# The inverse of the recurrent scan: doubled into U in 64 columns, and one 128-column product at the end

**Trace summary.** One profiled execution on the slowest core, in us unless ns is written; L12 is line 12 of the kernel. 1 busy time (PEld: TensorE's weight loads), 2 busy tenths in 40 slices (PEclk: granted clock), 3 DMA queues, 4 the chain that ended last, 5 costly groups with the idle time before them and its releaser, 6 DMA issues. The chain is left out here.

```text
span 3640.1 us, 49554 instructions
## 1 busy us (share of the span) xinstructions
PE 2962.6 (81%) x18386; PEld 1630.9 (45%) x18386; DVE 2789.4 (77%) x4796; ACT 1875.4 (52%) x2961; POOL 2071.7 (57%) x1116
## 2 busy tenths in 40 slices
PE   8968999657489748999999899998999989757733
PEld 3438888534367513344434443443434443334412
DVE  3566767666411129999999999999999999977688
ACT  2343333214211137677776777677776777524344
POOL 0024454312400116889999899998999989942100
PEclk8878788768599869999999999999999999988856
DMA  1000000000323243444444454444444444430000
GB/s 50 0 1 4 4 4 4 8 21 0 119 92 126 72 111 124 158 145 165 152 151 145 142 176 154 143 153 139 168 151 151 148 142 151 146 111 1 15 8 23
DMA packets 120570, 343.61 MB, mean 94 GB/s; under 512 B 14875, under 2 KB 45554, under 8 KB 119570
## 3 DMA queue, kind: packets, MB, share of 16 engines
q1 hardware_dynamic: 114450, 331.91, 27.3%
q0 software_dynamic: 3072, 6.00, 0.9%
q10 hardware_dynamic: 2816, 2.62, 0.2%
HBM read 328.21 MB, written 14.68 MB: 94 GB/s over the span
## 5 line engine op out<-in xcount | busy, mean ns | idle before, releaser
L2033 POOL TENSOR_TENSOR mb_h<-mb_h,mb_BC 128x1024 f32<-128x1024 f32 x512 | 1213.8, 2386 | 231.7 <-DVE mb_h L2320 229.7
L2320 DVE TENSOR_TENSOR_SCAN mb_h<-mb_dA,mb_bx 128x512 f32<-128x512 f32 x1024 | 1188.2, 1201 | 38.2 <-ACT mb_dA L2176 38.2
L2419 PE MATMUL mb_y<-mb_h,ident 128*128 128x512 f32 x2048 | 952.5, 608 | 92.8 <-POOL mb_h L2033 92.6
L2176 ACT ACTIVATE mb_dA<-mb_delta,mb_A 128x511 f32<-128x511 f32 x1024 | 660.9, 713 | 233.3 <-DVE mb_h L2320 215.1
L2316 DVE TENSOR_TENSOR mb_bx<-mb_du,mb_BC 128x512 f32<-128x512 f32 x1024 | 651.1, 682 | 23.0 <-DMA mb_BC<-mamba_BC 21.9
L2419 PEld LDWEIGHTS mb_y<-mb_h,ident 128*128 128x128 f32 x2048 | 379.1, 192 | 629.8 <-issue 413.4
L250 PE MATMUL mb_p<-mb_xT,mb_in_w 128*128 128x512 f32 x512 | 267.2, 671 | 75.9 <-ACT mb_sz L2092 69.9
L250 PE MATMUL mb_p<-mb_upad,mb_convd 128*128 128x512 f32 x512 | 225.0, 592 | 0.8 <-ACT mb_upad L2080 0.8
L250 PEld LDWEIGHTS mb_p<-mb_xT,mb_in_w 128*128 128x128 f32 x512 | 109.0, 217 | 226.5 <-issue 135.1
L1738 DVE TENSOR_TENSOR me_h<-me_s,me_p 128x320 f32<-128x320 f32 x64 | 31.2, 488 | 220.2 <-ACT me_s L1715 220.2
L1692 POOL DMA_INDIRECT me_y<-expert_results,slot x32 | 31.0, 968 | 258.1 <-DMA expert_results<-me_oe 248.7
(11 more groups left out here) (441 smaller groups left out, 5528.7 us busy)
## 6 DMA issues: line engine op xcount, KB each, us to landing
mb_BC<-mamba_BC SPq DMA_DIRECT2D x256, 1024.0 KB, 5.3
me_W<-in_L_ffn_W SPq DMA_DIRECT2D x24, 1024.0 KB, 9.6
mb_in_w<-in_L_attn_in_proj_w SPq DMA_DIRECT2D x4, 1024.0 KB, 5.0
mb_convd<-in_mamba_taps SPq DMA_DIRECT2D x4, 1024.0 KB, 7.1
expert_rows<-me_zero SPq DMA_DIRECT2D x1, 2560.0 KB, 10.3
x<-in_x SPq DMA_DIRECT2D x4, 512.0 KB, 5.4
me_xe<-expert_rows SPq DMA_DIRECT2D x8, 256.0 KB, 10.6
expert_results<-me_oe ACTq DMA_DIRECT2D x8, 256.0 KB, 7.6
```

Source lines behind the costliest of these rows:

```text
L2033: tt(hk, hk, buffer(k, it)[:, 1, :, :], ALU.mult).then_inc(*pos(f"hc_{k}{part}"))
L2176: i = av(dA[k % 2][:, c, s, 1:], delta[:, it % 2, mc, 1:], ACT.Exp, scale=A[:, MC * layer(it) + mc, n:n + 1])
L2320: nc.vector.tensor_tensor_scan(h[k % NBUF][:, c, s, :], dA[k % 2][:, c, s, :], bx[s][:, :], 0.0, ALU.mult, ALU.add).then_inc(*dvs(f"sc{s}_ ...
L2419: i = mm(ybank[c][:, :], m.ident[:, :], h[k % NBUF][:, c, s, :], start=False, stop=e == HALF - 1 and s == SU - 1)
```

**Old kernel.**

| what | value |
|---|---|
| time, median of 3 runs | 3636.67 us (3620.93 to 3638.96) |
| the profiled execution | 3641.87 us, its span 3640.1 us |
| mean granted TensorE clock of the span | 0.881 of full speed |
| first and last scan product (columns of `rs_p`) | 259.5 us and 693.2 us into the span, 16 tiles |
| TensorE busy from 259 to 694 us | 394.32 of 435 us |
| VectorE, ScalarE, GpSimd busy in the same stretch | 290.58, 160.59, 201.59 us |
| granted clock of the scan's stretches of 27 us | 0.75 to 0.84 |
| VectorE's add into X (line 889) | 320 times, median 291 ns |

**Computes.**

```python
def step(S, inp):
    rt, dt, kt, vt, at, bt = inp
    sa = jnp.einsum('bhij,bhj->bhi', S, at)
    S = S * dt[:, :, None, :] + sa[..., None] * bt[:, :, None, :] + vt[..., None] * kt[:, :, None, :]
    y = jnp.einsum('bhij,bhj->bhi', S, rt)
    return (S, y)
_, ys = jax.lax.scan(step, S0, (r_, decay, k_, v_, a_, b_))
```

**Patch.**

`PQ` gets a third part, and becomes `UPQ`: U is the transposed inverse itself, 64 columns wide. GpSimd makes its first term, identity plus the first power. Step 0 makes only the two squares. Steps 1 to 4 multiply U by Q into 64 columns of PSUM, and VectorE adds them to U. A new step 5 multiplies X once by U, 128 columns wide, and VectorE copies the product to X. ScalarE copies P and Q as before, and after step 3 it copies Q instead of P.

```diff
--- before.py
+++ after.py
@@ -691,7 +691,7 @@
         tm = sb("rs_tm", [P, 3, W2])
         vs = sb("rs_vs", [P, W2])
         Ac = [sb(f"rs_Ac{h}", [P, 2, 2, CH]) for h in range(H1)]
-        PQ = [sb(f"rs_PQ{h}", [P, 2, 2 * CH]) for h in range(H1)]
+        UPQ = [sb(f"rs_UPQ{h}", [P, 3, 2 * CH]) for h in range(H1)]
         A2 = [sb(f"rs_A{h}", [P, 4, 2, CH]) for h in range(H1)]
         X = [sb(f"rs_X{h}", [P, 2, N1]) for h in range(H1)]
         RT = sb("rs_RT", [P, DC, P])
@@ -707,11 +707,11 @@
         LAST = NL - 1
         signal = lambda name, steps: Steps(sem(f"rs_{name}"), steps, 1)
         each = lambda name: " ".join(f"{name}{h}" for h in heads) + " "
-        pe = signal("tensor", "tr " + each("lv") + each("q") + " ".join(f"n{h}{k}" for k in range(5) for h in heads) + " rp mn y1")
+        pe = signal("tensor", "tr " + each("lv") + each("q") + " ".join(f"n{h}{k}" for k in range(6) for h in heads) + " rp mn y1")
         dve = signal("vector", " ".join(f"ac{h}{l}" for h in heads for l in range(NL)) + " "
-                     + " ".join(f"x{h}{k}" for k in range(5) for h in heads) + " rp mt")
+                     + " ".join(f"x{h}{k}" for k in range(1, 6) for h in heads) + " rp mt")
         act = signal("scalar", "tm " + each("q") + " ".join(f"n{h}{k}" for k in range(4) for h in heads) + " nn")
-        pool = signal("pool", "vs " + each("xa") + each("bd"))
+        pool = signal("pool", "vs " + each("xa") + each("bd") + each("id"))
         dvf, acf = signal("vector_f", "cum dif"), signal("scalar_f", "ep em")
         dvc, dvb, pof = signal("vector_c", "clip"), signal("vector_b", "base end"), signal("pool_f", "left right")
         pes, dvs, acs = signal("tensor_s", "s0 s1 s2 s3 y"), signal("vector_s", "s0 s1 s2 s3 carry"), signal("scalar_s", "y")
@@ -764,6 +764,9 @@
                         po.wait_ge(*pe.at("y1", it - 1))
                         tt(full(A2[h]), Ac[h][:, :, :, :].rearrange("p x y (o t) -> p (x y) o t", o=1).broadcast_to([P, 4, 2, CH]),
                            m.parity[:, :, :].rearrange("p (o j) t -> p o j t", o=1).broadcast_to([P, 4, 2, CH]), ALU.mult).then_inc(*pool(f"bd{h}"))
+                    for h in heads:
+                        po.wait_ge(*pool.at(f"bd{h}", it))
+                        tt(UPQ[h][:, 0, :], A2[h][:, 0, :, :].rearrange("p x t -> p (x t)"), eye64[:, :], ALU.add).then_inc(*pool(f"id{h}"))
                     if it + 1 < NT:
                         factors(it + 1)
 
@@ -796,13 +799,13 @@
                         state_y(it - 1)
                     for h in heads:
                         a.wait_ge(*pe.at(f"q{h}", it))
-                        nc.scalar.activation(PQ[h][:, 1, :], bank[h][:, 2 * CH:4 * CH], ACT.Copy)
+                        nc.scalar.activation(UPQ[h][:, 2, :], bank[h][:, 4 * CH:6 * CH], ACT.Copy)
                         nc.scalar.activation(X[h][:, 1, :], bank[4 + h][:, N1:P], ACT.Copy).then_inc(*act(f"q{h}"))
                     for k in range(4):
                         for h in heads:
-                            n = 2 if k < 3 else 1
+                            first = 1 if k < 3 else 2
                             a.wait_ge(*pe.at(f"n{h}{k}", it))
-                            nc.scalar.activation(PQ[h][:, 0:n, :], bank[h][:, 0:2 * n * CH].rearrange("p (x t) -> p x t", x=n), ACT.Copy).then_inc(*act(f"n{h}{k}"))
+                            nc.scalar.activation(UPQ[h][:, first:, :], bank[h][:, 2 * first * CH:6 * CH].rearrange("p (x t) -> p x t", x=3 - first), ACT.Copy).then_inc(*act(f"n{h}{k}"))
                     a.wait_ge(*dve.at("mt", it))
                     for q in range(NCH):
                         i = nc.scalar.activation(NN[:, q, :, :], bank[q][:, 0:W2].rearrange("p (h x i) -> p h x i", h=DC, x=2)[:, :, 1, :], ACT.Copy)
@@ -883,10 +886,13 @@
                         carry(it - 1)
                     if following:
                         clip(it + 1)
-                    for k in range(5):
+                    for k in range(1, 5):
                         for h in heads:
                             v.wait_ge(*pe.at(f"n{h}{k}", it))
-                            nc.vector.tensor_tensor(X[h][:, :, :], bank[4 + h][:, 0:P].rearrange("p (x i) -> p x i", x=2), X[h][:, :, :], ALU.add).then_inc(*dve(f"x{h}{k}"))
+                            nc.vector.tensor_tensor(UPQ[h][:, 0, :], bank[4 + h][:, 0:2 * CH], UPQ[h][:, 0, :], ALU.add).then_inc(*dve(f"x{h}{k}"))
+                    for h in heads:
+                        v.wait_ge(*pe.at(f"n{h}5", it))
+                        nc.vector.tensor_copy(X[h][:, :, :], bank[4 + h][:, 0:P].rearrange("p (x i) -> p x i", x=2)).then_inc(*dve(f"x{h}5"))
                     v.wait_ge(*pe.at("rp", it))
                     v.wait_ge(*pes.at("y", it - 1))
                     for q in range(NCH // 2):
@@ -987,30 +993,35 @@
                         t.wait_ge(*dve.at(f"ac{h}{LAST}", it))
                         t.wait_ge(*pool.at(f"bd{h}", it))
                         for s in pairs:
-                            mm(bank[h][s, 2 * CH:4 * CH], power(h)[s, :], m.ident[s, s], start=True, stop=True)
+                            mm(bank[h][s, 4 * CH:6 * CH], power(h)[s, :], m.ident[s, s], start=True, stop=True)
                         for s in pairs:
                             i = mm(bank[4 + h][s, N1:P], chunks(h, KA)[s, :], vs[s, h * N1:(h + 1) * N1], start=True, stop=True)
                         i.then_inc(*pe(f"q{h}"))
-                    for k in range(5):
+                    for k in range(6):
                         for h in heads:
                             if k == 0:
                                 t.wait_ge(*act.at(f"q{h}", it))
-                                if h == 0:
-                                    t.wait_ge(*pool.at(f"xa{H1 - 1}", it))
+                            elif k < 5:
+                                t.wait_ge(*act.at(f"n{h}{k - 1}", it))
+                                t.wait_ge(*(dve.at(f"x{h}{k - 1}", it) if k > 1 else pool.at(f"id{h}", it)))
                             else:
-                                t.wait_ge(*act.at(f"n{h}{k - 1}", it))
-                                t.wait_ge(*dve.at(f"x{h}{k - 1}", it))
-                            Pk, Qk = (PQ[h][:, 0, :] if k else power(h)), PQ[h][:, 1, :]
+                                t.wait_ge(*dve.at(f"x{h}4", it))
+                                t.wait_ge(*pool.at(f"xa{h}", it))
+                            Uk, Qk = UPQ[h][:, 0, :], UPQ[h][:, 2, :]
+                            Pk = UPQ[h][:, 1, :] if k else power(h)
+                            if k < 4:
+                                for s in pairs:
+                                    mm(bank[h][s, 4 * CH:6 * CH], Pk[s, :], Qk[s, :], start=True, stop=True)
                             if k < 3:
                                 for s in pairs:
-                                    mm(bank[h][s, 2 * CH:4 * CH], Pk[s, :], Qk[s, :], start=True, stop=True)
-                            if k < 4:
-                                for s in pairs:
-                                    mm(bank[h][s, 0:2 * CH], Qk[s, :], Pk[s, :], start=True, stop=True)
+                                    i = mm(bank[h][s, 2 * CH:4 * CH], Qk[s, :], Pk[s, :], start=True, stop=True)
                             for s in pairs:
-                                i = mm(bank[4 + h][s, 0:P], Pk[s, :], X[h][s, :, :].rearrange("p x i -> p (x i)"), start=True, stop=True)
+                                if 0 < k < 5:
+                                    i = mm(bank[4 + h][s, 0:2 * CH], Qk[s, :], Uk[s, :], start=True, stop=True)
+                                elif k == 5:
+                                    i = mm(bank[4 + h][s, 0:P], Uk[s, :], X[h][s, :, :].rearrange("p x i -> p (x i)"), start=True, stop=True)
                             i.then_inc(*pe(f"n{h}{k}"))
-                    t.wait_ge(*dve.at(f"x{H1 - 1}4", it))
+                    t.wait_ge(*dve.at(f"x{H1 - 1}5", it))
                     for h in heads:
                         hp, po = half[h]
                         for q, s in enumerate(pairs):
```

**After the run.** Run time went down by 0.61%.

The changed kernel takes 3608.59 us (median of 9 runs, 3600.64 to 3618.27), the kernel before 3634.47 us beside it (median of 9 runs). The ratio is 0.9939, with a 95% interval of 0.9925 to 0.9953: some 22 us less, 17 to 27 us by the interval. (The ratio goes by all executions and is not the quotient of the two medians, which lie 26 us apart.) The profiled execution took 3618.27 us, with a span of 3616.5 us, and its mean granted clock was 0.888 where it had been 0.881.

A forecast was written before the change was run, and what follows sets the result against it. TensorE's gapless products were taken to bound the doubling: 1.8 us less per tile, with about 0.2 us given back to a new wait, net 1.6 us per tile, 26 us in all. Forecast 3610 us, between 3593 and 3629 us.

The forecast's parts named there:

- the engine that sets the pace: Doubling of the 16 scan tiles: TensorE, its products gapless, while VectorE's 0.29 us add ends and waits for the next product.
- The sum: Doubling of each scan tile: net 1.6 us less per tile, 26 us in all.
- 1.8 us less of products: TensorE in each tile's doubling, four heads at full clock: 4 x (1.10 - 0.44 - 0.22) us saved.
- the new wait: TensorE before step 5: head 0's product (0.30 us) and add (at most 0.29 us) outlast step 4's 0.45 us; about 0.2 us.
- the half-clock stretch: TensorE in the doubling: probably keeps its length, then covering step 1 instead of step 0's wide products; nothing more counted.
- The rest of a tile: Each tile outside the doubling: follows TensorE, so the net 1.6 us per tile carries through.
- GpSimd: hidden, as expected: GpSimd's new terms of U: 0.3 us each, ending near 459.6 us, before step 1 needs them, hardly delaying the factors.
- The rival with the slower time: New wait before step 5 adds a half-clock stretch per tile: 2.5 us, 40 us in all, 3651 us; slower by over 0.5%: 0.08.
- the present stretch: Half-clock stretch already in each tile, taken as about 5 us; another as long was to cost some 2.5 us.

**Why the prediction was right.**

The prediction gave 3610 us, between 3593 and 3629 us, and faster as the likeliest; 3608.59 us was measured, 0.9939 of the kernel before. It gave faster by over 0.5% a chance of 0.68; the interval of the ratio, 0.47% to 0.75% faster, reaches just below that line.

**Main cause: TensorE's columns.** In the doubling the products of four heads follow one another without a gap, and the kernel multiplied all 128 columns of X five times. The change does it once, and doubles 64 columns instead. With those products made 128 columns wide again, and nothing else put back, the kernel took 3632.07 us, 1.0008 of the kernel before: the gain was gone. With VectorE's adds made 128 columns wide again it stayed at 0.9921. Narrowing the product to half of X alone, in the kernel before, gave 0.9930. So the engine that sets the pace, and the amount, were read rightly.

**The sum: 1.6 us per tile expected, 1.63 us measured in the doubling (9.59 to 7.96 us).** Its terms were not each exact. At full clock I counted 1.8 us less of products. A 64-column product of one head takes 0.117 us rather than 0.11 in the changed kernel, so that 16 replaced products save 0.10 us each; step 0's, counted at its full-clock price, gives what step 5 takes. That makes 1.6 us. Less the new wait, the part of the doubling that does not depend on the clock fell by about 1.35 us (8.2 to 6.85 us). The other 0.3 us is the half-clock stretch, which I had taken to keep its length: by the granted clock, the doubling ran 2.85 us at the half clock before and 2.25 us after. Two errors of 0.2 to 0.3 us cancelled, so that the sum came out to 0.03 us is luck.

**The rest of a tile was to follow TensorE; up to the next tile's transposes it no longer did.** Before, the transposes of the next tile came straight behind TensorE's own products; after, they wait 0.62 us in the mean for ScalarE's copies into `rs_NN`, which follow VectorE's MT, the matrices of the state's steps. The list of waits of the changed kernel's TensorE has them as

```profile
PE rs_p L977 <- ACT rs_NN L811: 9.5, 13, 0.9
```

(us in total, times, longest), and that of the kernel before has no such wait. TensorE's last product in this stretch starts 0.8 us earlier than before (5.45 instead of 6.25 us behind the first product with X), with 1.1 instead of 3.0 us of the stretch at the half clock, and the transposes come only 0.2 us earlier. The tile still fell by 1.68 us, so that this cost nothing of the 1.63 us; it kept the better clock from giving more.

**The new wait: 0.2 us expected, 0.25 us measured.** It lies one place earlier than I put it: step 4 of four heads lasts 0.72 us for 0.47 us of products, because a head's product, its add and the hand-over take 0.70 us (the last head's products of steps 3 and 4 start at 476.38 and 477.08), and step 5 follows directly. I had put the product and the add at 0.59 us and the hand-over at nothing. Leaving out step 4 altogether shortened the doubling by 0.76 us, about its 0.47 us of products and the wait.

```profile
476.38 1.03 PE L1020 MATMUL rs_p<-rs_UPQ 64*64 64x64 f32 x20
```

**GpSimd: hidden, as expected, but with little to spare.** Its four terms (identity plus the first power, one for each head) took 1.9 us per tile in the mean, where I had estimated 1.2: 0.32 us each as a median, as estimated, but up to 0.77 us for those made while VectorE clipped the next tile's exponentials. They were ready before step 1 in all but one of the 16 tiles even so; there the last head's term came 0.36 us after the step's start, and TensorE waited for none of them in the doubling. What I overlooked is behind them: GpSimd's last factor for the next tile now ends 1.6 us after the first product with the finished X in the mean, instead of 0.55 us before it. The terms are the smaller part of that shift. With the wide products back and the terms in place the factor ended 0.1 us after that product; with half of X left unmultiplied in the kernel before, and no terms at all, it ended 1.67 us after it. So it is the shorter doubling above all that overtakes GpSimd. VectorE's first base factor, both of whose operands lie in SBUF, then takes 1.15 us in the mean instead of 0.41. At this length of the doubling that is hidden behind the products with X. With step 4 left out it was not: the doubling shrank by 0.76 us, the stretch behind it grew by 0.75 us, and the kernel took 0.9946 of the time before, no less than the changed one (the scan's granted clock fell too, from 0.83 to 0.77). I take it that the next gain in this doubling has to come with less or earlier work of GpSimd; no run had both a shorter doubling and an earlier GpSimd, so that is not shown.

The Trainium skill, "SBUF — State Buffer", section "SBUF: two separate sides", says that VectorE and GpSimd take one port pair as an exclusive lock for a whole instruction, and that a VectorE operation with two SBUF inputs is among those that need it. The traces agree: a 0.41 us product begun 0.24 us behind a GpSimd product lasted 2.57 us, while VectorE's 256 adds into U, with one operand in PSUM, never took more than 0.226 us.

**Why GpSimd makes the first term.** Given to VectorE instead, right behind its clip of the next tile's exponentials, the term met GpSimd's factors: it lasted up to 2.39 us, TensorE waited 15.0 us in the scan for the adds held up behind it, the doubling took 9.50 us instead of 7.96, and the kernel took 0.9993 of the time before. So where that term stands is worth about as much as the whole change.

**The rival with the slower time** (3651 us) was a further half-clock stretch brought in by the new wait. Its price took the present stretch to be about 5 us; the trace before has 10.7 us at the half clock in a tile, so that figure had no row behind it. It did not come with a wait of 0.25 us: the scan's granted clock rose from 0.80 to 0.83 in the mean. A half-clock stretch did come where the first term was moved to VectorE, after a pause of 1.73 us. The Trainium skill, "TensorE: Matmul & The Clock Gate", section "What's actually happening", says that the gate follows how busy the array has been. That trace agrees: full clock before the pause, products at twice the distance from the pause's end for 3 us.

What stays open is why the changed kernel's doubling had less of the half clock. It goes with TensorE's columns: with them put back the doubling had 2.9 us of it again, with VectorE's adds alone put back 2.4 us. But these are single executions, which part of a tile meets the half clock differs from tile to tile (0 to 3.7 us of the doubling in one of them), and no run shows how the columns bring it about.

**What to carry to other kernels.**

When a chain of doublings is bound by the columns of TensorE, apply the doubled matrix to itself in its own width and multiply the wide right-hand side once at the end; the added round costs its columns and what the path from product over add to the next product is longer than them (0.76 us here for 0.47 us of columns). Count how long the other engines' side work lasts beside the shortened part: here a further 0.76 us less in the doubling gave nothing, as GpSimd's factors ended later than VectorE's next operation on SBUF alone began. Before giving a small term to another engine, look at what runs beside it; an operation of 0.2 us cost up to 2.4 us.

**What the runs showed of the hardware.**

- VectorE's operations with two SBUF operands that began during one of GpSimd's factors mostly ended 0.1 to 0.4 us after it: 2.37 us for a 128x64 add that takes 0.21 us alone, and 2.57 us for a 128x256 product that takes 0.41 us alone. With the first term on VectorE this befell 22 of 30 such adds. The other eight began within 0.24 us of the factor's start and took 0.22 us; then the factor took 2.31 us instead of 2.04.
- GpSimd's 128x64 add took 0.32 us as a median, and 0.76 to 0.77 us beside VectorE's clip, whose second operation took 0.80 us in most tiles where it had taken 0.68 before.
- A pause of TensorE of 1.73 us, with full clock before it, was followed by 3 us at the half clock; the pause of 0.38 us before the first product with the finished X, one in each tile, was in the tile shown followed by products at full clock.
